# Mamba block and mixture of experts in one kernel: pair steps started in the first scan group

## What was changed

Twelve pairs (0 to 11) are put into group 0, one beside each of the states 4 to 15; group 3 keeps four. The scatter goes by columns (each token's lowest slot first), and a small computation in the prologue says for each of the first 16 pairs how many columns must have arrived before it can be loaded. The slot weights c8 are computed by DVE in group 6, no longer in the prologue. Of the ends of softplus (dt, and dt u), DVE keeps groups 0 and 1, and POOL does groups 2 to 7 within groups 1 to 5. Group 0 has a ring of five buffers in place of 16. The last tile's gathers have a semaphore each, and some buffers are placed elsewhere.

```diff
+FIRST = 12
+EARLY = 16
...
-        hc_first = whole + [wdt[:], xg[:, 0].rearrange("p j d -> p (j d)"), xg[:, 1].rearrange("p j d -> p (j d)"),
...
+        hc_first = [hc[:, 1], dA[:, 1]] + hps[::-1] + [hc[:, 0]]
...
+            def load_early(p):
+
+                c = sp.value_load(need[0:1, p:p + 1], min_val=1, max_val=K)
+                sp.wait_ge(cols_ok, c)
+                load_x(p, p % 4)
+
             sp.wait_ge(z_ps, G)
             for i in range(2):
                 load_w(i, i)
-            sp.wait_ge(scat, 16 * NT * K)
-            sp.wait_ge(acc_ok, 3 * PART + C)
-            for i in range(4):
-                load_x(i, i)
+            sp.wait_ge(rt, RT_NEED)
+            for p in range(4):
+                load_early(p)
+            sp.wait_ge(sp_v, SP_DONE)
+
+            for p in range(FIRST):
+                sp.wait_ge(ye_ok, p + 1 + C)
+                load_w(p + 2, (p + 2) % 4)
+                sp.wait_ge(yc_ok, p + 1 + C)
+                store_y(p, p % 2)
+                sp.wait_ge(t_ok, p + 1)
+                load_early(p + 4)
+            sp.wait_ge(cols_ok, K)
...
-            for t in range(NT):
-                for k in range(K):
+
+            def arrived(c):
+
+                pool.wait_ge(scat[c], 16 * NT)
+                pool.sem_inc(cols_ok, 1)
+
+            for c in range(K):
+                k = K - 1 - c
+                for t in range(NT):
+                    if c and t == NT // 2:
+                        arrived(c - 1)
                     pool.indirect_dma_start(
                         slot_x, bass.IndirectOffsetOnAxis(ap=slot[:, t * K + k:t * K + k + 1], axis=0),
-                        x_sb[:, t, :], None).then_inc(scat, 16)
-
+                        x_sb[:, t, :], None).then_inc(scat[c], 16)
+            arrived(K - 1)
+            pool.wait_ge(acc_ok, NS - 2 + C)
...
+            def dt_end(g, done):
+
+                nc.gpsimd.tensor_tensor(at(dt_sb, g), at(dt_sb, g), at(sp_l, g), ALU.add).then_inc(sp_p, 1)
+                pool.wait_ge(sp_p, done + 1)
+                nc.gpsimd.tensor_tensor(at(dtu, g), at(dt_sb, g), at(u_g, g), ALU.mult).then_inc(sp_p, 1)
...
+            with pool.Fori(G1, GH) as g:
+                group(g, {1: (g + 1, 2 * g - 2)})
+            group(GH, {1: (GH + 1, 4), 2: (G - 1, 6)})
             pool.wait_ge(row_ok[0], NS + 1)
...
             for g in range(G):
-                softplus(g)
-            dve.wait_ge(sp_v, SP_STEPS * G)
+                log1p(g)
+            for g in range(OWN_DT):
+                own_dt(g)
+            dve.wait_ge(sp_v, SP_DONE)
...
+            def first(n):
+
+                if n % 4 == 0:
+                    dve.wait_ge(bc_ld[n // 4], 32)
+                if n == 0:
+                    spread_u(0, 0, 0)
+                dve.wait_ge(dbv_ok, n + 1)
+                scan(0, n, n % 2, dA_light(n))
+                if n >= AHEAD0:
+                    hidden(n - AHEAD0, n % 2)
...
+            def heavy(p):
+
+                for n in range(NS):
                     dve.wait_ge(dbu_ok, (GH - G1) * NS + n + 1)
-                    scan(GH, n, j)
-                    hidden(V_HEAVY + n, j)
-                    if j == 0:
-                        dve.wait_ge(hp_ok, (GH - G1) * QG + q + 1)
-                    times_c(GH, n, j)
-                    if rows:
+                    scan(GH, n, n % 2)
+                    if n % 4 == 1:
+                        hidden(p + n // 4, n // 4 % 2)
...
+            for g in range(GT, G):
+                count = (g - GT + 1) * NS
+                pair0(g, 0, count)
+                finish_group(g - 1)
+                for q in range(1, QG - 1):
+                    if g == GT and q < 5:
+                        slot_weights(2 * q - 2)
+                    pair0(g, q, count)
+                pair0(g, QG - 1, count, (g + 1,) if g < G3 else ())
             finish_group(G3)
...
             for k in range(K):
+                dve.wait_ge(g_end[k], 16)
...
+            for n in range(AHEAD0 - 2):
+                sum_states(0, n, hc_first, 1)
+            for m in range(FIRST):
+                step(m // 4, m % 4)
+                sum_states(0, m + AHEAD0 - 2, hc_first, 1)
```

More of the change, by code:

```diff
@@ L88, in program @@
         tau = sb("tau", [E, TILES])
+        lim = sb("lim", [K, EARLY])
+        low = sb("low", [P, K])
+        lowest = sb("lowest", [K, 1])
+        reach = sb("reach", [K, EARLY])
+        need = sb("need", [1, EARLY], I32)
         pars = sb("pars", [P, DT, NPAR])
@@ L181, in program @@
         sp_x, sp_s, sp_c, sp_ln, sp_v, a_exp, small = map(sem, "sp_x sp_s sp_c sp_ln sp_v a_exp small".split())
-        scat, ld_res = sem("scat"), sem("ld_res")
+        sp_p = sem("sp_p")
+        scat = [sem(f"scat{k}") for k in range(K)]
+        cols_ok, ld_res = sem("cols_ok"), sem("ld_res")
         dA_ok, dbu_ok, dbv_ok, scan_ok, hc_ok, hp_ok, acc_ok, y_out, yz_ok = map(
@@ L193, in program @@
         g_ld = [sem(f"g_ld{i}") for i in range(4)]
+        g_end = [sem(f"g_end{k}") for k in range(K)]
         z_ps, z_ok, c8_eq, c8_pr, c8_ok = map(sem, "z_ps z_ok c8_eq c8_pr c8_ok".split())
@@ L205, in program @@
         RT_K8 = RT_KEY + NT
-        RT_SLOT, RT_SLOT1, RT_TILE = RT_K8 + 1, RT_K8 + 2, RT_K8 + 3
-        SP_STEPS = 3
-        G1, GH, G2, G3 = 1, DT - 1, G - 2, G - 1
+        RT_SLOT, RT_SLOT1, RT_LOW, RT_TILE, RT_LOWEST, RT_REACH, RT_NEED = range(RT_K8 + 1, RT_K8 + 8)
+        OWN_DT = 2
+        SP_DONE = G + 2 * OWN_DT
+        ENDS = 2 * (G - OWN_DT)
+        G1, GH, GT, G3 = 1, DT - 1, G - 2, G - 1
         QG = NS // 2
         RING, PART = 8, 4
+        RING0, AHEAD0, LAST = len(hc_first), NS - FIRST, 2 * NS
         LIGHT = 3 * QG // 2
-        V_HEAVY, V_LAST = (GH - G1) * LIGHT, (GH - G1) * LIGHT + 2 * QG
-        assert V_LAST + (G2 - GH - 1) * LIGHT == PAIRS
+        HEAVY = PAIRS - FIRST - (GT - G1 - 1) * LIGHT
+        V_HEAVY, V_LAST = FIRST + (GH - G1) * LIGHT, FIRST + (GH - G1) * LIGHT + HEAVY
+        assert HEAVY == NS // 4 and FIRST + 4 == EARLY
         ZERO_DMAS = 16
@@ L288, in steps @@
                     store_y(p, i % 2)
-            with sp.Fori(0, PAIRS // 4 - 1) as O:
+            with sp.Fori(FIRST // 4, PAIRS // 4 - 1) as O:
                 steps(O)
@@ L344, in add_pair, with group @@
                 nc.gpsimd.tensor_tensor(hps[j], hc[:, 0], hc[:, 1], ALU.add).then_inc(hp_ok, 1)
[L346 to L354, removed]
+            def dt_end(g, done):
+                nc.gpsimd.tensor_tensor(at(dt_sb, g), at(dt_sb, g), at(sp_l, g), ALU.add).then_inc(sp_p, 1)
+                pool.wait_ge(sp_p, done + 1)
+                nc.gpsimd.tensor_tensor(at(dtu, g), at(dt_sb, g), at(u_g, g), ALU.mult).then_inc(sp_p, 1)
+            def group(g, ends):
+                for q in range(QG // 2):
+                    for i in range(2):
+                        for j in range(2):
+                            spread_u(g, 4 * q + 2 * i + j, j)
+                        add_pair((g - G1) * QG + 2 * q + i - 1, 1 - i)
+                    for h, (n, done) in ends.items():
+                        if h == q:
+                            dt_end(n, done)
+            pool.wait_ge(sp_v, SP_DONE)
+            with pool.Fori(G1, GH) as g:
+                group(g, {1: (g + 1, 2 * g - 2)})
+            group(GH, {1: (GH + 1, 4), 2: (G - 1, 6)})
             pool.wait_ge(row_ok[0], NS + 1)
[L356 to L359, removed]
+            with pool.Fori(DT, GT) as g:
+                group(g, {1: (g + 1, 2 * g)})
+            add_pair((GT - G1) * QG - 1, 1)
             for j in range(2):
@@ L470, in _ @@
                 nc.vector.tensor_tensor(both[i], both[i], half[:, i], ALU.bitwise_or).then_inc(rt, 1)
+            nc.vector.tensor_reduce(low[:], k8[:].rearrange("p t k -> p k t"), AX.X, ALU.min).then_inc(rt, 1)
             dve.wait_ge(pe_r, 5)
             nc.vector.tensor_scalar(tile_e[:], PS[4][0:1, P:P + TILES], float(E - 1), None, ALU.min).then_inc(rt, 1)
-            for d in range(1, DT):
-                conv_block(d)
-            nc.vector.tensor_tensor(pick[:], ident[0:3 * 2 * NS, 0:2 * NS], ident[0:3 * 2 * NS, 2 * NS:2 * 2 * NS], ALU.add).then_inc(picked, 1)
[L477 to L495, removed]
+            conv_block(1)
+            conv_block(2)
+            dve.wait_ge(pe_r, 6)
+            nc.vector.tensor_reduce(lowest[:], PS[4][0:K, 2 * P:3 * P], AX.X, ALU.min).then_inc(rt, 1)
+            dve.wait_ge(rt, RT_LOWEST)
+            nc.vector.tensor_scalar(reach[:], lim[:], lowest[:], None, ALU.is_ge).then_inc(rt, 1)
+            conv_block(3)
+            nc.vector.tensor_tensor(pick[:], ident[0:3 * 2 * NS, 0:2 * NS], ident[0:3 * 2 * NS, 2 * NS:2 * 2 * NS], ALU.add).then_inc(picked, 1)
+            dve.wait_ge(pe_r, 7)
+            nc.vector.tensor_copy(need[:], PS[4][0:1, 3 * P:3 * P + EARLY]).then_inc(rt, 1)
             dve.wait_ge(a_exp, 1)
@@ L610, in pair0 @@
                         spread_u(after[0], 0, 0)
[L611 to L615, removed]
```

(176 more changed lines are left out.)

78 lines of the change are left out of this document (37 added, 41 removed).

## The computation

```python
xn = layernorm(x)                                   # x: 2 x 512 x 256
# branch 1: selective state space, d_inner 512, 16 states
x_, z = split(xn @ in_proj.T);  u = silu(causal_conv4(x_))
dt, Bm, Cm = split(u @ x_proj.T)
dt = softplus(dt @ dt_proj.T + 2 * bias)
h[l] = exp(dt[l] * A) * h[l-1] + dt[l] * Bm[l] * u[l]   # for 16 states
y = (sum over states of h * Cm + u * D) * z
attn = y @ out_proj.T
# branch 2: 64 experts, top 8 per token, 1024 tokens
probs = softmax(xn @ gate.T);  w, idx = top_k(probs, 8)
ffn = sum over k of w[k] * (silu(xn @ w1[idx[k]].T) * (xn @ w3[idx[k]].T)) @ w2[idx[k]].T
out = x + attn + ffn
```

## Where the time went without the edit

| what | before |
|---|---|
| median of three runs | 511.34 us |
| profiled execution | 508.99 us, span 506.8 us |
| busy, share of the span | PE 428.6 us (85%), DVE 430.6 (85%), ACT 247.2 (49%), POOL 293.5 (58%) |
| clock granted to TensorE, mean | 0.919 of full speed |
| DMA | 132.29 MB, mean 261 GB/s |
| scan of one state on DVE (line 572) | 1325 ns mean (1230 ns where the decay comes from a bank) |
| product with C on DVE (line 578) | 686 ns |
| dt u B on POOL (line 337), on DVE (line 565) | 1277 ns, 675 ns |

### One profiled run, no edit

How to read it: one execution, slowest core, us unless ns; L and a number is a source line. 1 busy time by engine, 2 the same in 40 slices (tenths; PEclk the granted TensorE clock), 3 DMA queues, 4 the chain that set the end, 5 groups by cost and what they waited for, 6 DMA issues and landing times.

```text
span 506.8 us, 9083 instructions
## 1 busy us (share of the span) xinstructions
PE 428.6 (85%) x2136; PEld 303.0 (60%) x2136; DVE 430.6 (85%) x646; ACT 247.2 (49%) x469; POOL 293.5 (58%) x260
## 2 busy tenths in 40 slices
PE   1986998038889999999999996999999959887996
PEld 1732433011257887788778884788878836455654
DVE  5288999989989898878789995888889889999994
ACT  1245278032435655455555655565556632454560
POOL 2000678777756676666545434566756637777772
PEclk9997999555569999999999998999999988998999
DMA  8999299822249999999999998899999944333432
GB/s 280 429 425 422 99 327 401 350 94 103 103 128 279 347 324 312 314 324 325 337 330 339 327 312 282 270 297 320 346 335 322 338 138 122 104 113 106 123 105 88
DMA packets 55417, 132.29 MB, mean 261 GB/s; under 512 B 7616, under 2 KB 11712, under 8 KB 53344
## 3 DMA queue, kind: packets, MB, share of 16 engines
q1 hardware_dynamic: 49248, 115.21, 65.5%
q0 software_dynamic: 6144, 16.79, 10.2%
HBM read 88.39 MB, written 43.58 MB: 260 GB/s over the span
## 4 chain that ended last, share of the span: by engine, by line
SPq 29%; POOL 28%; issue 18%; DMA 12%; PE 9%; DVE 3%; ACT 1%; POOLq 1%; DVEq 0%; ACTq 0%
POOL slot_x L329 13%; SPq L260 11%; SPq L261 7%; DMA slot_x<-bc 6%; DMA slot_y<-x_sb 5%; PE bank L1004 4%; SPq L236 4%; POOL xT L371 4%; SPq L264 3%; SPq L267 3%; POOL win L371 3%; POOL dt_sb L371 3%; POOL dtu L371 3%; PE bank L1015 2%; PE bank L1031 2%
## 5 line engine op out<-in xcount | busy, mean ns | idle before, releaser
L337 POOL TENSOR_TENSOR dbu<-dtu,bc 128x512 f32 x80 | 102.1, 1277 | 100.3 <-DVE bank L572 88.8
L329 POOL DMA_INDIRECT slot_x<-x_sb,slot x64 | 68.3, 1067 | 69.0 <-DMA slot_x<-bc 49.8
L572 DVE TENSOR_TENSOR_SCAN bank<-dA,dbu 128x512 f32<-128x512 f32 x68 | 90.1, 1325 | 10.3 <-POOL dbu L337 1.7
L756 ACT ACTIVATE dA<-dt_sb,a_neg 128x512 f32<-128x512 f32 (+1 forms) x68 | 49.3, 727 | 67.1 <-DVE bank L572 67.1
L572 DVE TENSOR_TENSOR_SCAN bank<-bank,dbu 128x512 f32<-128x512 f32 x60 | 73.8, 1230 | 5.8
L782 ACT COPY x_sb<-bank 128x512 f32<-128x512 f32 x66 | 38.7, 586 | 71.7 <-DMA slot_y<-x_sb 69.5
L1004 PE MATMUL bank<-x_sb,wring 128*128 128x128 f32 x528 | 66.9, 281 | 0.9 <-DMA wring<-w_moe 0.9
L1004 PEld LDWEIGHTS bank<-x_sb,wring 128*128 128x128 f32 x528 | 63.9, 197 | 2.0 <-DMA wring<-w_moe 1.0
L578 DVE TENSOR_TENSOR hc<-bank,bc 128x512 f32<-128x512 f32 x90 | 61.7, 686 | 1.8 <-POOL hp L344 0.4
L756 ACT ACTIVATE bank<-dt_sb,a_neg 128x512 f32 x60 | 41.7, 695 | 9.7 <-DVE bank L572 9.6
L592 DVE SCALAR_TENSOR_TENSOR gt<-th,bank 128x256 f32<-128x256 f32 x65 | 27.0, 415 | 22.2 <-ACT th L776 21.6
(11 more groups left out here) (180 smaller groups left out, 795.1 us busy)
## 6 DMA issues: line engine op xcount, KB each, us to landing
wring<-w_moe SPq DMA_DIRECT2D x64, 384.0 KB, 4.4
slot_y<-x_sb SPq DMA_DIRECT2D x66, 256.0 KB, 4.8
slot_x<-bc SPq DMA_DIRECT2D x16, 1024.0 KB, 22.0
xT<-w_moe SPq DMA_DIRECT2D x32, 384.0 KB, 4.9
win<-w_moe SPq DMA_DIRECT2D x32, 384.0 KB, 4.5
bc<-bc_dram SPq DMA_DIRECT2D x8, 1024.0 KB, 15.9
xg<-slot_x SPq DMA_DIRECT2D x32, 256.0 KB, 4.6
xT<-slot_x SPq DMA_DIRECT2D x16, 256.0 KB, 5.0
```

The lines of the kernel that those rows point to most:

```text
L329: pool.indirect_dma_start(slot_x, bass.IndirectOffsetOnAxis(ap=slot[:, t * K + k:t * K + k + 1], axis=0), x_sb[:, t, :], None).then_inc(sc ...
L337: nc.gpsimd.tensor_tensor(dbu[:, j], at(dtu, g), bc[:, bass.ds(n, 1), 0].rearrange("p a l -> p (a l)"), ALU.mult).then_inc(dbu_ok, 1)
L572: nc.vector.tensor_tensor_scan(H[:], dA[:, j] if fall is None else fall, dbu[:, j], 0.0, ALU.mult, ALU.add).then_inc(scan_ok, 1)
L756: nc.scalar.activation(dA[:, j] if fall is None else fall, at(dt_sb, g), ACT.Exp, scale=a_neg[:, bass.ds(g, 1), bass.ds(n, 1)].rearrange(" ...
```

## Expected

The prediction took the pair steps, with PE and DMA nearly full, to hold the kernel from group 1 to the end of group 5. Terms 7 - 2 - 14 + 3 + 12 gave about +6 on 511.3: 517 us, 8 in 10 between 503 and 528.

## Timing with the edit

The edit cost 3.8% of the run time.

The changed kernel takes 530.49 us (median of ten runs, 528.75 to 534.59) against 511.51 us in the same session (ten runs, 508.26 to 514.63): ratio 1.0382, 95% interval 1.0343 to 1.0422. It is slower by about 19 us. The profiled execution took 528.92 us, span 527.2 us.

A forecast was written before the change was run, and what follows sets the result against it.

The forecast's parts named there:

- Group 0 filled with pairs, group 1 about 7 us later: Group 0: states with a pair take nearer 4.4 us, it does not end earlier, and group 1 begins near 153, 7 us later.
- A warmer clock in group 1 gives 2 us back: Group 1: its warmer clock gives back 2 of the 7 us by which it begins later.
- the ends of softplus on POOL take 3: POOL: the ends of softplus, 2.6 us each, delay some states, a cost of 3 us.
- Tail 12 us longer: Tail on DVE, already without gaps: weights add 14.7 us, only the 2.9 us wait for the last gather comes off.
- Group 3 falls from 72 to 58 us: Group 3: about 2.9 us a state for scan, times C and row copy, with stalls at four pairs; 14 us less.
- The strongest way to the other side: Group 3 at DVE's pace (50 us, 22 less) and group 0 ending at 146 despite the pairs; then about 500 us.

## Looking back

### Why the prediction was wrong

The forecast was slower by about 6 us, 503 to 528; measured was slower by 19 us, 530.5. The direction was right, the size was not, and one term of the sum, the gain of 14 us in group 3, carries nearly the whole error. The stretches below run from POOL's first product dt u B of one group to that of the next, in one profiled execution each.

**Group 0 filled with pairs, group 1 about 7 us later.** Right. The prologue became 15.1 us shorter (first scan at 90.8 instead of 105.9), and then each of the twelve states with a pair took 4.0 to 4.5 us instead of 2.5, at a DMA share of 0.96 and PE busy 56 of 61 us. Group 1 began 7.6 us later. Of the 15 us won in the prologue none reached group 1, because the pairs fill group 0 up to PE and DMA; which of the two sets the pace there was not separated.

**A warmer clock in group 1 gives 2 us back, the ends of softplus on POOL take 3.** The first was too large: group 1 changed by -0.7 us, at a clock of 1.00 instead of 0.97. The second had the right size in the wrong place: groups 2 and 4 changed by -0.4 and 0 us, but with all those ends done by DVE before group 0, group 3 took 3.4 us less. The kernel as a whole then took 533.5 us, 3 us more and not clear of noise, since group 1 began 6.4 us later.

**Tail 12 us longer.** Right: 12.2 us. DVE had almost no gaps there, the twelve slot-weight operations of 1.22 to 1.23 us came in, and only the 2.9 us that it used to wait for the last gather came off. With the weights back in the prologue the tail fell from 104.4 to 93.4 us and the kernel to 526.5 us, and the two stretches up to the end of group 1 grew by 7.5 us. In the kernel before, the slot weights were nearly free where they stood: with them left out of the kernel before, it took 510.6 us against 510.9, because group 1's pairs waited for the scatter anyway.

**Group 3 falls from 72 to 58 us.** This is the step that failed. Group 3 took 72.7 us, with four pairs instead of sixteen. The estimate added up DVE's instructions (2.9 us a state and "stalls at the four pairs") as if DVE set the pace. What sets it is a loop through PE, POOL, DVE and ACT, each of which takes its work in program order. PE's sum of two states waits for POOL's addition, which waits for DVE's product with C. The matmuls that spread the second sequence's B and C rows (the row matmuls) and the pair step stand behind that sum in PE's stream. DVE's row copy waits for the row matmuls, and its part of the pair step's silu gate waits, through ACT, for PE's multiplications; the next scan and the next product with C stand behind these two in DVE's stream. In the changed kernel PE waited 4.4 or 5.9 us in one piece for POOL in each of the last three quarters of the group, DVE 7.6 us in all for the rows and 5.5 us for the gate, and the last 54 us of group 3 went by at 18 us a quarter, with no engine busy for more than three quarters of it. With only PE's order changed in that group, the sum behind the step and the rows, those two waits of DVE fell to 1.3 us and nothing, group 3 took 60.3 us and the kernel 518.5. That shows the cause: of the 14 us forecast as a gain, about 12 were locked in that order (72.1 us before the change, 60.3 with the order mended). The Trainium skill, page "PSUM — Partial Sum Buffer", section "Engine vs sequencer instructions", says that the queues of ACT, DVE and POOL are strictly first in, first out and that matmuls start in program order. This case's trace agrees: by the semaphores that they wait for the row matmuls were free to go (both copies of the last rows were long done, ACT had waited 6.3 us and DVE 2.4 us for the next), and they started at 285.6, behind the sum at 283.75.

Two smaller effects lengthened the same loop. First, the clock: in the stretches of group 3 in which PE was busy 9.4 to 11.4 of 18 us the granted clock was 0.69 and 0.78 of full speed, and the sum of two states took 2.05 us in some places instead of 1.10. With matmuls that nothing reads put into PE's waits the clock was 0.97 and group 3 took 67.5 us, 5.2 less. Second, POOL beside DVE: a scan in group 3 has both inputs in SBUF, the core's on-chip memory, and took 1.22 us alone and 2.13 us beside a POOL addition, which itself took 2.18 instead of 1.26. Even in the mended order the 16 scans took 1683 ns on the mean, DVE was busy 55 of 62 us, and the mended group 3 came to 60.3 us, 2 us above the 58 that were forecast for it. The page "GPSIMD Engine Reference" of the Trainium skill, section "1. Specifications", says that POOL's ports to that memory are shared with DVE and that DVE instructions with two inputs there contend for them. The trace agrees: the scans that read their decay from a bank of PSUM, and so have one input in SBUF, stay at 1230 ns on the mean. These effects overlap with the order and with each other, so their savings may not be added.

**So the main cause of the measured outcome** is this: the change put 12.2 us into a tail that DVE already filled and 7.6 us before group 1, and the stretch that was to pay for both, group 3, gave nothing back, since without its pairs it was held by the order of the waits between PE, POOL and DVE (72.7 us; 60.3 with only that order changed). With the weights back in the prologue and PE's order mended the kernel took 513.4 us, ratio 1.0056 (1.0026 to 1.0086) to the kernel before: 17 of the 19 us are gone. What remains is the later start of group 1, larger than the gain of 12 us that group 3 then shows over the kernel before. Whether fewer pairs in group 0, or another split of them, would turn the balance was not tried.

**The strongest way to the other side** was group 3 at DVE's pace, 50 us, and group 0 ending at 146. Neither came: even in the mended order DVE itself is busy for 55 us in group 3, and group 0 ended at about 151.

### What to carry to other kernels

Taking work off a stretch shortens it only if that work's engine set its pace; before forecasting the gain, follow the chain of waits that will be left, engine by engine in program order, not the sum of one engine's instructions. Where a matmul that waits for a slow engine stands in front of one that others wait for, swap them: here a change of two lines was worth 12 us. And before moving work off the prologue, look at whether something else (here a scatter) ends later anyway, and whether the place that it moves to has any gap.

### What the runs showed of the hardware

- In two stretches of 18 us in which PE was busy for 9.4 and 10.0 us the mean granted clock was 0.69; in the stretch before them, with PE busy for 8.8 us, it was still 0.98, and with PE busy for 45 of 47 us in the next group it was back at 0.97. The same sum of 128x512 took 2.05 us in some places and 1.02 to 1.10 us in others. In group 0 of the kernel before, at a granted clock of 0.50 and so at the lower of the two levels, 1.2 GHz, it took 2.04 us. Matmuls that nothing reads brought the clock back to 0.97 and made the stretch 5 us shorter, though the kernel only from 530.5 to 527.0 us, which is within noise.
- POOL and DVE slow each other when both read two operands from SBUF: scan 1.22 against 2.13 us, POOL's addition 1.26 against 2.18 us. They look like taking turns, not like sharing: a POOL product that began at 280.21 ended at 281.47, the scan begun at 280.43 ended at 282.56, and the POOL addition begun at 281.43 ended at 283.61, each 1.05 to 1.09 us after the one before it.
- 12 pair steps beside a scatter ran at 359 GB/s and a DMA share of 0.96 and took 4.0 to 4.5 us each, hardly more than in group 3 of the kernel before, where 16 ran without it (66 us, 4.1 us each).
